# An AdaLN and ternary-weight FFN kernel: y turned by DMA instead of TensorE from the fourth pair of tiles on, with two PSUM buffers for o

**Profiler page.** The page is one execution under the profiler, slowest core; times in us unless marked ns, Lnnn a source line. Parts: engine busy times, 40 slices in busy tenths (PEclk is TensorE's granted clock), DMA queues, the critical chain, the costliest instruction groups (busy, mean ns, idle before and its releaser), DMA issues.

```text
span 110.5 us, 2768 instructions
## 1 busy us (share of the span) xinstructions
PE 98.6 (89%) x811; PEld 71.5 (65%) x825; DVE 93.7 (85%) x270; ACT 83.6 (76%) x112; POOL 45.8 (41%) x56
## 2 busy tenths in 40 slices
PE   5995595929999999999999999999999997999980
PEld 1444263717668787878787878787878775677760
DVE  5167978598798989898989898989898989998881
ACT  4027978757988979796979697969796979799800
POOL 6577507432616252525353434343434343444400
PEclk9999999999999999999999999999999999999998
DMA  1897586356005430633062407230202020302035
GB/s 5 298 297 246 160 310 202 77 153 205 13 0 145 149 112 7 148 136 111 11 213 72 116 3 189 96 113 6 95 0 95 0 95 0 101 0 98 0 97 194
DMA packets 14660, 12.06 MB, mean 109 GB/s; under 512 B 4596, under 2 KB 13908, under 8 KB 14652
## 3 DMA queue, kind: packets, MB, share of 16 engines
q1 hardware_dynamic: 14172, 11.34, 33.8%
q0 software_dynamic: 336, 0.62, 1.9%
q10 hardware_dynamic: 144, 0.00, 0.1%
HBM read 7.34 MB, written 4.62 MB: 108 GB/s over the span
## 4 chain that ended last, share of the span: by engine, by line
PE 73%; DVE 7%; DMA 7%; ACT 4%; issue 4%; SPq 1%; ACTq 0%
PE h_ps L392 21%; PE o_ps L429 21%; PE y_ps L381 14%; PE gt_ps L413 11%; DMA w_in<-in_w 7%; PE yt_ps L355 4%; ACT y_mag L747 2%; DVE g_max L566 2%; DVE y_max L542 2%; PE h_ps L429 2%; ACT g L756 1%; ACT w_t L782 1%; DVE g_mag L730 1%; DVE w_low L609 1%; DVE x_all L597 0%
## 5 line engine op out<-in xcount | busy, mean ns | idle before, releaser
L333 POOL TENSOR_SCALAR g_mag<-g,g_inv 128x1024 f32<-128x1024 f32 x31 | 34.7, 1119 | 49.3 <-DVE g_inv L584 49.3
L566 DVE TENSOR_REDUCE g_max<-g 128x1 f32<-128x1024 f32 x32 | 38.8, 1212 | 2.7 <-ACT g L756 2.5
L763 ACT ACTIVATE g_t<-gt_ps 128x1024 bf16<-128x1024 f16 x30 | 30.8, 1028 | 9.4 <-PE gt_ps L413 9.4
L756 ACT ACTIVATE g<-h_ps,h_scale 128x1024 f32<-128x1024 f32 x32 | 35.9, 1121 | 2.3 <-PE h_ps L392 2.3
L392 PE MATMUL h_ps<-w_t,y_t 128*128 128x512 bf16 x114 | 31.0, 379 | 1.3 <-ACT w_t L782 0.6
L429 PE MATMUL o_ps<-w_t,g_t 128*128 128x256 bf16 x224 | 29.0, 273 | 0.1
L429 PEld LDWEIGHTS o_ps<-w_t,g_t 128*128 128x128 bf16 x224 | 21.8, 98 | 8.8 <-issue 0.5
L413 PE MATMUL gt_ps<-ident,g_mag 128*128 128x128 f16 x248 | 18.9, 220 | 0.2 <-DVE g_mag L730 0.2
L381 PE MATMUL y_ps<-x_all,mix 128*128 (+1 forms) x64 | 17.3, 393 | 1.2 <-ACT mix L777 1.2
L413 PEld LDWEIGHTS gt_ps<-ident,g_mag 128*128 128x128 f16 x248 | 16.4, 98 | 2.9 <-DVE g_mag L730 0.5
L392 PEld LDWEIGHTS h_ps<-w_t,y_t 128*128 128x128 bf16 x128 | 11.2, 98 | 8.5 <-ACT w_t L782 0.8
(11 more groups left out here) (71 smaller groups left out, 61.4 us busy)
## 6 DMA issues: line engine op xcount, KB each, us to landing
out<-x_all SPq DMA_DIRECT2D x15, 256.0 KB, 2.2
x_all<-in_x SPq DMA_DIRECT2D x7, 512.0 KB, 3.9
w_in<-in_w SPq DMA_DIRECT2D x2, 512.0 KB, 4.6
w_in<-in_w SPq DMA_DIRECT2D x4, 256.0 KB, 3.3
x_all<-in_x SPq DMA_DIRECT2D x2, 256.0 KB, 4.9
mix_dram<-mix_samples SPq DMA_DIRECT2D x1, 384.0 KB, 2.9
mix<-mix_dram SPq DMA_DIRECT2D x24, 16.0 KB, 1.8
out<-x_all SPq DMA_DIRECT2D x2, 128.0 KB, 1.9
```

The lines of the kernel that those rows point to most:

```text
L333: nc.gpsimd.tensor_scalar(g_mag[:, k, :], g[:, k, :], g_inv[:, k:k + 1], MAGIC, ALU.mult, ALU.add).then_inc(g_mag_ready, 1)
L566: nc.vector.tensor_reduce(g_max[:, k:k + 1], g[:, k, :], AX.X, ALU.max, apply_absolute_value=True).then_inc(g_max_done, 1)
L756: nc.scalar.activation(g[:, k, :], h_ps[k % 2][:, :], ACT.Gelu_apprx_tanh, scale=h_scale[:, k:k + 1]).then_inc(g_ready, 1)
L763: nc.scalar.activation(g_t[:, k, :], turned[:, :], ACT.Copy, bias=-HALF_OFFSET).then_inc(g_t_ready, 1)
```

**Old kernel.**

- time, median of 3 runs: 112.76 us (112.0 to 113.07)
- profiled execution: 112.24 us, of which 110.5 us are the span of the trace
- busy, share of the span: PE 89%, DVE 85%, ACT 76%, POOL 41%
- granted clock of TensorE, mean: 0.995 of full speed
- chain that ended last: PE 73%, DVE 7%, DMA 7%, ACT 4%, issue 4%
- same chain, by line: h_ps L392 21%, o_ps L429 21%, y_ps L381 14%, gt_ps L413 11%, yt_ps L355 4%

**Computes.**

```python
def _act_quant(x):                      # per row: 8-bit steps
    scale = 127.0 / jnp.clip(jnp.max(jnp.abs(x), axis=-1, keepdims=True), EPS)
    return jnp.clip(jnp.round(x * scale), -128.0, 127.0) / scale

def _weight_quant(w):                   # whole matrix: -1, 0, 1
    scale = 1.0 / jnp.clip(jnp.mean(jnp.abs(w)), EPS)
    return jnp.clip(jnp.round(w * scale), -1.0, 1.0) / scale

# x (128, 32, 256), cond (128,) in 1..198, cond_w (200, 32, 32), w1 (1024, 256), w2 (256, 1024)
y = jnp.einsum('bct,bcd->bdt', x, cond_w[cond])
h = gelu(einsum('bsd,hd->bsh', act_quant(y), weight_quant(w1)))      # tanh form
out = x + einsum('bsd,hd->bsh', act_quant(h), weight_quant(w2))
```

**Change tried.** From pair 3 on, ScalarE writes the rounded y as int16 (`y_int`), SP turns it by a transposing DMA from SBUF to SBUF (`y_turned`), and VectorE copies that to bf16. Pairs 0 to 2 are still turned by TensorE, pair 2 earlier than before, and its scales come ahead of the loop's first steps. The bank that y's turning leaves becomes a second buffer for o, used by every second tile; tile 1's g is turned in it before that, and the last tile but one's g in the bank of o. In the loop VectorE copies the last pair and takes the scales of the next before it takes the maximum of g. Two stores' loop on SP is written out, and the semaphore for results counts from two (`o_free`).

```diff
+    TURNED = 3
+        y_int = sb("y_int", [P, 2, 2 * D], I16)
+        y_turned = sb("y_turned", [P, 2, 2 * D], I16)
+        o_of = [o_ps, yt_ps[:, :].bitcast(F32)]
 # SP
+            def turn_pair(pair, n):
+                sp.wait_ge(y_int_ready, pair + 1 - TURNED)
+                sp.wait_ge(y_int_ready, pair + 1 - TURNED)
+                sp.sem_inc(turn_issued, 1)
+                sp.dma_start_transpose(y_turned[:, n, :].rearrange("p (c q) -> p c q", q=P),
+                                       y_int[:, n, :]).then_inc(y_turned_in, 16)
             def store(pair):
-                sp.wait_ge(result_ready, 2 * pair + 2)
+                sp.wait_ge(o_free, 2 * pair + 2 + len(o_of))
...
             sp.wait_ge(y_ready, 4)
+            turn_pair(3, 1)
             load_mix(3, 1)
             with sp.Fori(1, QUADS // 2 - 1) as i:
                 for parity in range(2):
                     quad = 2 * i + parity
+                    turn_pair(2 * quad, 0)
                     store(2 * quad - 4)
                     sp.wait_ge(x_in, 16 * quad + 32)
                     load_x(QUAD * (quad + 2), QUAD).then_inc(x_in, 16)
+                    turn_pair(2 * quad + 1, 1)
                     store(2 * quad - 3)
                     sp.wait_ge(y_ready, 2 * quad + 2)
                     load_mix(quad + 2, parity)
-            with sp.Fori(2 * (QUADS - 4), TILES // 2 - 1) as pair:
+            for quad in range(QUADS - 2, QUADS):
+                for n in range(2):
+                    turn_pair(2 * quad + n, n)
+                    store(2 * quad - 4 + n)
+            for pair in range(TILES // 2 - 4, TILES // 2 - 1):
                 store(pair)
 # TensorE
             mix_pair:
-                if not isinstance(pair, int) or pair >= 1:
+                if not isinstance(pair, int) or pair > TURNED:
+                    pe.wait_ge(y_int_ready, pair - TURNED)
+                elif pair >= 1:
                     pe.wait_ge(y_mag_ready, pair)
             turn:
                 if isinstance(s, int) and s == TILES - 2:
+                    turned = o_ps[:, :].bitcast(F16)
+                    pe.wait_ge(o_free, TILES - 5 + len(o_of))
+                elif isinstance(s, int) and s == 1:
                     turned = yt_ps
+                    pe.wait_ge(y_t_ready, TURNED)
             down:
-                sums = o_ps
+                sums = o_of[k % 2]
                 if isinstance(s, int) and s >= TILES - len(last_sums):
                     sums = last_sums[s - TILES]
-                elif not isinstance(s, int) or s >= 1:
-                    pe.wait_ge(result_ready, s)
+                else:
+                    pe.wait_ge(o_free, s + 1)
             step:
                 if stage1_n is not None:
-                    stage1(i + 1, parity, stage1_n)
+                    mix_pair(i + 1, parity, stage1_n)
             up(3, 3, 1)
+            turn_pair(2, 0)
+            mix_pair(1, 1, 1)
             pe.wait_ge(w2_low_done, 1)
             turn(0, 0)
-            turn_pair(2, 0)
-            mix_pair(1, 1, 1)
             turn(1, 1)
...
-            turn_pair(2 * QUADS - 1, 1)
 # VectorE
             def copy_pair(pair, n):
-                dve.wait_ge(yt_ps_ready, pair + 1)
-                nc.vector.tensor_scalar(y_t[:, n, :], yt_ps[:, 0:2 * D], -HALF_OFFSET, None,
-                                        ALU.add).then_inc(y_t_ready, 1)
+                if isinstance(pair, int) and pair < TURNED:
+                    ... as before
+                else:
+                    dve.wait_ge(y_turned_in, 16 * (pair + 1 - TURNED))
+                    nc.vector.tensor_copy(y_t[:, n, :], y_turned[:, n, :]).then_inc(y_t_ready, 1)
             stage1_step:
                     result(s - 4, k)
-                tile_max(s, k)
                 copy_pair(pair - 1, 1 - n)
                 pair_max(pair, n)
-                tile_step(s, k)
+                pair_h_scale(1 - n)
                 pair_step(pair, n)
-                tile_o_scale(s, k)
                 pair_inv(pair, n)
-                pair_h_scale(1 - n)
-                tile_inv(s, k)
+                tile_max(s, k)
+                tile_scales(s, k)
             ahead of the loop:
             tile_scales(0, 0)
+            pair_max(2, 0)
+            pair_step(2, 0)
+            pair_inv(2, 0)
+            tile_max(1, 1)
+            tile_scales(1, 1)
             dve.wait_ge(w2_t_ps, 1)
             unturned(w2_low ...).then_inc(w2_low_done, 1)
-            pair_max(2, 0)
+            copy_pair(2, 0)
...
-            pair_step(2, 0)
-            tile_max(1, 1)
-            pair_inv(2, 0)
-            tile_scales(1, 1)
-            stage1_step(0, 2, 3, 1)
+            pair_h_scale(0)
+            tile_max(2, 2)
+            pair_max(3, 1)
+            tile_step(2, 2)
+            pair_step(3, 1)
+            tile_o_scale(2, 2)
+            pair_inv(3, 1)
+            tile_inv(2, 2)
             step(0, 3)
 # ScalarE
             def round_pair(pair, n):
                 act.wait_ge(y_inv_ready, pair + 1)
+                if not isinstance(pair, int) or pair >= TURNED:
+                    for e in range(2):
+                        ins = nc.scalar.activation(y_int[:, n, e * D:(e + 1) * D], y_ps[:, e * D:(e + 1) * D],
+                                                   ACT.Copy, scale=y_inv[:, 2 * n + e:2 * n + e + 1])
+                    ins.then_inc(y_int_ready, 1)
+                    return
             ahead of the loop:
             gelu(1, 1, 0)
+            round_pair(2, 0)
             gelu(2, 2, 1)
             act.wait_ge(w2_t_ps, 2)
             signs(w2_t ...)
-            round_pair(2, 0)
+            gelu(3, 3, 1)
             copy_turned(0, 0)
-            step(0, 3, 1)
+            round_pair(3, 1)
+            copy_turned(1, 1)
```

More of the change, by code:

```diff
@@ L31 @@
 BF16 = mybir.dt.bfloat16
+I16 = mybir.dt.int16
 I32 = mybir.dt.int32
@@ L167, in adaln_ffn @@
         yt_ps_ready = sem("yt_ps_ready")
+        y_int_ready = sem("y_int_ready")
+        y_turned_in = sem("y_turned_in")
+        turn_issued = sem("turn_issued")
         y_t_ready = sem("y_t_ready")
@@ L177, in adaln_ffn @@
         o_ready = sem("o_ready")
-        result_ready = sem("result_ready")
+        o_free = sem("o_free")
         last_rounded, last_turned = sem("last_rounded"), sem("last_turned")
@@ L278, in _ @@
                     load_mix(quad + 2, parity)
-            with sp.Fori(2 * (QUADS - 4), TILES // 2 - 1) as pair:
+            for quad in range(QUADS - 2, QUADS):
[3 more added lines that the diff above has]
+            for pair in range(TILES // 2 - 4, TILES // 2 - 1):
                 store(pair)
             for tile in (TILES - 2, TILES - 1):
-                sp.wait_ge(result_ready, tile + 1)
+                sp.wait_ge(o_free, tile + 1 + len(o_of))
                 sp.dma_start(out_rows[:, tile:tile + 1, :], x_tiles[:, tile:tile + 1, :]).then_inc(stored, 16)
@@ L350, in turn_pair @@
                 pe.wait_ge(y_mag_ready, pair + 1)
-                if not isinstance(pair, int) or pair >= 1:
+                if pair >= 1:
                     pe.wait_ge(y_t_ready, pair)
@@ L431, in down @@
                 ins.then_inc(o_ready, 1)
-            def stage1(quad, parity, n):
-                turn_pair(2 * quad + n - 1, (n - 1) % 2)
-                mix_pair(quad, parity, n)
             def step(i, k, stage1_n=None, parity=0):
@@ L558, in copy_pair @@
             def copy_pair(pair, n):
-                dve.wait_ge(yt_ps_ready, pair + 1)
-                nc.vector.tensor_scalar(y_t[:, n, :], yt_ps[:, 0:2 * D], -HALF_OFFSET, None,
-                                        ALU.add).then_inc(y_t_ready, 1)
+                if isinstance(pair, int) and pair < TURNED:
+                    dve.wait_ge(yt_ps_ready, pair + 1)
+                    nc.vector.tensor_scalar(y_t[:, n, :], yt_ps[:, 0:2 * D], -HALF_OFFSET, None,
+                                            ALU.add).then_inc(y_t_ready, 1)
+                else:
+                    dve.wait_ge(y_turned_in, 16 * (pair + 1 - TURNED))
+                    nc.vector.tensor_copy(y_t[:, n, :], y_turned[:, n, :]).then_inc(y_t_ready, 1)
             def tile_max(s, k):
@@ L594, in result @@
                 dve.wait_ge(o_scale_done, s + 1)
-                sums = last_sums[s - TILES] if isinstance(s, int) and s >= TILES - len(last_sums) else o_ps
+                sums = last_sums[s - TILES] if isinstance(s, int) and s >= TILES - len(last_sums) else o_of[k % 2]
                 row = x_all[:, bass.ds(s * D, D)]
                 nc.vector.scalar_tensor_tensor(row, sums[:, 0:D], o_scale_of(s, k), row,
-                                               ALU.mult, ALU.add).then_inc(result_ready, 1)
+                                               ALU.mult, ALU.add).then_inc(o_free, 1)
             def weight_mean(total, mean):
@@ L636, in stage1_step @@
                     result(s - 4, k)
-                tile_max(s, k)
```

(16 more changed lines are left out.)

**After the run.** The edit cost 4.4% of the run time.

The changed kernel took 117.75 us (117.67 to 118.43) against 112.91 us for the kernel before beside it (112.0 to 113.33): 1.044 times the time, interval 1.038 to 1.050. It is slower by 4.4%, where faster was forecast.

What follows compares the result with a forecast made beforehand. The prediction took TensorE to set the pace, with 5.51 us per pair of tiles. It summed 112.76 - 2.9 - 0.85 + 0.5 - 0.3 = 109.2 us, range 107.8 to 118.5 us.

Steps and rivals of the forecast that it cites:

- ScalarE, SP and VectorE have the room otherwise: VectorE's copy gets no longer: In the loop: engines other than TensorE have time to spare, and VectorE's copy adds 0.41 us at most.
- the 0.22 us a pair: TensorE's turn of y in the loop, taken out for pairs 3 to 15, all on the path: 2.9 us gained.
- The second buffer for o: Second PSUM buffer for o in TensorE's chain: frees nothing, since no step of the chain waits for a result.
- The slower outcome that was feared: In the loop: turning by DMA takes 3.8 us, TensorE waits 1.0 us in each of 13 periods, 122 us; slower 0.37.
- this ring: Loop's path through VectorE, ScalarE and DMA: DMA + 2.5 us against TensorE's 5.29 us; hidden up to a 2.8 us DMA.
- the third pair's earlier scales: Ahead of the loop: scales of the third pair taken earlier may give about 0.3 us.
- TensorE's last wait and turn: End of the loop: TensorE's 0.67 us idle for the last y_mag and 0.40 us turn both go, 0.85 us further gain.
- the wait for the last DMA: End of the loop: VectorE waits for the DMA ahead of the next maximum of g, about 0.5 us lost.

**Why the prediction was wrong.**

**Main cause.** The changed kernel is slower because VectorE's copy of the turned y, from int16 in SBUF to bf16 in SBUF, stands still until GpSimd's rounding of g is over. It takes 0.90 to 0.95 us in nine of the eleven pairs of the loop and 0.59 and 0.60 us in the other two, instead of 0.28 us. With it VectorE, not TensorE, sets the pace: 6.06 us for a pair instead of the 5.48 us of the kernel before. With the copy moved behind the maximum of y, two instructions swapped, the kernel took 111.18 us instead of 117.75 us. With GpSimd's instruction cut to an eighth and the copy left in its place, it took 110.04 us.

**The step that failed** was "ScalarE, SP and VectorE have the room otherwise: VectorE's copy gets no longer". The prediction priced the copy at 0.41 us at most, the length of the old copy, and that one reads PSUM. The new one, from SBUF to SBUF beside a running instruction of GpSimd, took up to 0.95 us. There was also little room. VectorE is busy for 85% of the whole span of the kernel before, but for 93% of its loop (48.40 of the 52 us from 36 to 88 us). The kernel before already had a warning, behind its loop, where VectorE's scale of two columns, from SBUF to SBUF, began 0.19 us after the start of GpSimd's rounding and took 0.96 us instead of 0.21 us:

```profile
94.81 1.12 POOL L333 TENSOR_SCALAR g_mag<-g,g_inv 128x1024 f32<-128x1024 f32 x1 [0.78 <-DVE g_inv L584]
...
95.00 0.96 DVE L555 TENSOR_SCALAR h_scale<-y_max,w_unit 128x2 f32<-128x2 f32 x1
```

The changed kernel's trace has copies of both kinds, from PSUM and from SBUF, ahead of its loop (start us, us, instruction):

```profile
22.50 1.12 POOL L356 TENSOR_SCALAR g_mag<-g,g_inv 128x1024 f32<-128x1024 f32 x1 [1.91 <-DVE g_inv L611]
22.83 0.41 DVE L585 TENSOR_SCALAR y_t<-yt_ps 128x512 bf16<-128x512 f16 x1
23.16 0.74 DVE L739 TENSOR_SCALAR w_t<-w_low 128x1024 bf16<-128x1024 bf16 x1
```

GpSimd is busy from 22.50 to 23.62 us. The copy from PSUM under it keeps its 0.41 us. The one from SBUF to SBUF takes 0.74 us, and 0.42 us in the kernel before, where GpSimd was idle:

```profile
21.81 0.42 DVE L708 TENSOR_SCALAR w_t<-w_low 128x1024 bf16<-128x1024 bf16 x1
```

The Trainium skill, page "SBUF — State Buffer", section "Who interferes with whom", says that copies, casts and tensor_scalar of VectorE in a mode with two ports contend with GpSimd, and that the one issued first holds the shared ports for its whole instruction while the other is blocked. The trace agrees: the cast, begun second, ends about 0.15 us after GpSimd in one pair after another. The section also says that `tensor_reduce` never contends on this chip. The trace agrees: the maximum of g, read from SBUF, took 1.21 us beside GpSimd's rounding (at 69.44 us) and 1.22 us without it (at 67.32 us). The page "VectorE: DVE Perf Modes", section "Why PSUM operands drop a tier", adds that such a mode needs both read ports of SBUF, so that an operand in PSUM rules it out; the copy from PSUM with its 0.41 us under a running GpSimd agrees.

**The second omission: the new order of VectorE.** The change also has VectorE take the copy, the maximum of y and its scales ahead of the maximum of g. The prediction took back 0.5 us for it behind the loop and put it at nothing in the loop. With the new order and a short copy a pair takes 5.48 to 5.51 us, no less than in the kernel before, and VectorE is still the pace; with VectorE's old order in the loop and the same copy it takes 5.27 us. The kernel with the new order and the swap took 111.18 us, the one with the old order 108.55 us, a difference of 2.6 us. In the old order the scales of y and of g alternate, and in the new one each small step follows the one that it needs. From the start of the first of copy, maximum of y and maximum of g to the start of the addition behind their scales VectorE took 2.53 and 2.52 us in the old order (two pairs, 60.79 to 63.32 us and 66.04 to 68.56 us). In the new one, with GpSimd's instruction cut short, it took 2.94 and 2.85 us (62.51 to 65.45 us and 67.95 to 70.80 us). How the 2.6 us divide between these small steps, the slightly longer copy and the later start of g's rounding was not taken apart.

**What held.** TensorE did pace the kernel before, and the 0.22 us a pair that its turn of y took are worth what was said, where VectorE leaves it the pace. With the old order of VectorE in the loop the period fell from 5.48 to 5.27 us, by 0.21 us, and the kernel took 108.55 us, where 109.2 us had been predicted for the change. The span fell by 3.6 us there: 0.7 us up to the fifth pair's maximum of y (31.18 to 30.51 us), where 0.3 us had been predicted ahead of the loop; 2.3 us in the eleven periods; and 0.6 us behind them, where 0.35 us had been predicted. The second buffer for o was put at nothing; it was not run alone.

**The slower outcome that was feared** was another one. The prediction saw a ring of the copy, the next pair's maximum and rounding, and the DMA that turns y, and it put this ring at the DMA's time and 2.5 us. It would have made TensorE wait with a DMA over 2.8 us, and 122 us was given for one of 3.8 us. The turning DMA landed 2.4 to 2.5 us after its issue, and its issue came 0.1 us after the rounding, so it stayed under the bound, and no copy in the steady loop waited for it. The outcome was slower, but not by the mechanism given for it. The range of 107.8 to 118.5 us held the 117.75 us only because it had been made wide for that other mechanism, and that was luck.

**Ahead of the loop and at its end.** Both together gave 0.7 us in the changed kernel, about the 0.65 us that the prediction has for them (0.3 us for the third pair's earlier scales, and 0.85 us for TensorE's last wait and turn less 0.5 us for the wait for the last DMA). That agreement says little, as the parts differ. That wait did not occur in the changed kernel (that copy took 0.29 us without a wait). VectorE was the pace there too, and its two-column scale took 1.10 us under GpSimd's rounding (0.96 us in the kernel before). With the old order of VectorE the wait did occur, 1.36 us before the last copy.

The sum closes: 6.3 - 0.7 = 5.6 us of span. Of the 9.2 us between the changed kernel and the one with VectorE's old order, 6.6 us go with the blocked copy (copy and maximum swapped) and 2.6 us with the rest of the order.

**What to carry to other kernels.**

When a change moves the input of a VectorE copy from PSUM to SBUF, price the copy again: alone it may be shorter (0.28 instead of 0.41 us), but beside a GpSimd instruction that works on SBUF it may last until that one ends. Lay GpSimd's instructions over VectorE's in time and put into their shadow what was not held up here, a reduction or a read from PSUM; in this kernel a swap of two neighbouring instructions was worth 6.6 us. And when a change takes time from the pacing engine, compute the next engine's time for a period in its new order, start to start, before the gain is booked: VectorE was busy for 85% of the span but for 93% of the loop, and 0.2 us a pair of order alone used up the whole gain.

**What the runs showed of the hardware that was not expected.**

- A DMA that turns 128x512 int16 from SBUF to SBUF holds SP's queue for 1.20 us, three times a plain issue (0.40 us), and lands 2.4 to 2.5 us after the start of its issue, hardly later than a plain store of 256 KB (2.2 us).
- A very small instruction can be held for the whole of GpSimd's: a tensor_scalar of 2 columns, begun 0.05 us after GpSimd's of 1.12 us, took 1.10 us instead of 0.21 us.
- GpSimd's rounding of 128 columns takes 0.37 us, that of 1024 columns 1.12 us: (1.12 - 0.37) / 896 = 0.84 ns a column. By an estimate from these two sizes, about 0.26 us are left without any column.
